# Fourier layers: 64-row products, transposes, 64x64 tiles and two rings of four banks

## What was changed

The transforms are split: `by_image` multiplies the 64 rows of one image by a 64 by 128 part of the matrix, and `by_channel` does the same for the 64 rows of one channel; each writes two PSUM banks. `to_real` keeps full-height products. Planes are turned with `transpose` instead of a product with the identity. `cat` is laid out with the channel innermost, so that two rows of all 64 channels are turned at once, and the last mixing becomes twelve 64x64 products of 256 columns for each piece, where it had three 128x128 ones of 512. ScalarE's and VectorE's banks become one ring of four each; forward and inverse alternate their two halves in four steps. VectorE's addition of one result becomes two of 256 elements.

```diff
-        cat = sb("cat", [P, 64, SIDE])
+        cat_rows = sb("cat", [P, SIDE, 64])
+        cat = cat_rows[:, :, :].rearrange("p h c -> p c h")
...
-        front_act_ps = ps("front_act_ps", [P, 2, 512])
-        front_vec_ps = ps("front_vec_ps", [P, 2, 512])
-        back_act_ps = ps("back_act_ps", [P, 2, 512])
-        back_vec_ps = ps("back_vec_ps", [P, 2, 512])
+        act_ps = ps("act_ps", [P, BANKS, 512])
+        vec_ps = ps("vec_ps", [P, BANKS, 512])
...
+            def to_write_two(self, i, name, j):
+                m = self.after(i, name, j)
+                nc.tensor.wait_ge(self.free, max(m - BANKS + 2, 0))
+                return self.banks[:, m % BANKS:m % BANKS + 2, :]
...
-            def to_half_way(ring, i, name, j):
-                read(ring, i, name, j, half_way[:, 2 * j:2 * j + 2, :].rearrange("p a n -> p (a n)"))
+            def to_half_way(i, name, j):
+                q, image = divmod(j, 2)
+                read(i, name, j, half_way[:, 4 * q:4 * q + 4, :].rearrange("p m (r i n) -> p i (m r) n", r=2, i=2)[:, image],
+                     view=lambda b: b.rearrange("p (m n) -> p m n", n=SIDE))
...
+            def by_image(i, name, q, planes, f):
+
+                banks = act_ring.to_write_two(i, name, 2 * q)
+                for m in range(4):
+                    for r, plane in enumerate(planes):
+                        for image, rows in enumerate(HALVES):
+                            ins = pe.matmul(banks[:, image, P * m:P * m + P], plane[rows, 2 * m:2 * m + 2, :].rearrange("p c h -> p (c h)"),
+                                            trans[rows, f, r, :].rearrange("p (c i n) -> p i c n", c=2, i=2)[:, image],
+                                            start=(r == 0), stop=(r == len(planes) - 1))
+                            if m == 3 and r == len(planes) - 1:
+                                ins.then_inc(act_made, 1)
+
+            def by_channel(i, name, q, f):
+
+                pe.wait_ge(act_free, act_ring.after(i, name, 2 * q + 2))
+                banks = vec_ring.to_write_two(i, name, 2 * q)
+                for m in range(4):
+                    for r in range(2):
+                        for a, rows in enumerate(HALVES):
+                            ins = pe.matmul(banks[:, a, P * m:P * m + P], half_way[rows, 4 * q + m, P * r:P * r + P],
+                                            trans[rows, f, r, :].rearrange("p (c i n) -> p i c n", c=2, i=2)[:, a],
+                                            start=(r == 0), stop=(r == 1))
...
             def forward(i):
...
-                for j in range(8):
-                    bank = front_act.to_write(i, "forward", j)
-                    for a in range(2):
-                        c = G + 4 * j + 2 * a
-                        ins = pe.matmul(bank[:, 256 * a:256 * a + 256], first[:, c:c + 2, :],
-                                        trans[:, FRFT if j < 4 else FFT, 0, :], start=True, stop=True)
-                    ins.then_inc(front_act_made, 1)
...
+                for step in range(5):
+                    if step < 4:
+                        by_image(i, "forward", step, (first[:, G + 8 * step:G + 8 * step + 8, :],), FRFT if step < 2 else FFT)
+                    if step:
+                        by_channel(i, "forward", step - 1, FRFT if step < 3 else FFT)
...
-                    ins = pe.matmul(bank[:, P * b:P * b + P], block_of(plane, 4 * half + b), ident[:, :], start=True, stop=True)
+                    ins = pe.transpose(bank[:, P * b:P * b + P], block_of(plane, 4 * half + b), ident[:, :])
...
             def final(i):
...
-                        for r in range(8):
-                            for im in (slice(0, 64), slice(64, 128)):
-                                ins = pe.matmul(bank[im, 64 * r:64 * r + 64], cat[:, :, 8 * j + r], ident[:, im],
-                                                start=True, stop=True)
+                        for m in range(4):
+                            ins = pe.transpose(bank[:, P * m:P * m + P],
+                                               cat_rows[:, 8 * j + 2 * m:8 * j + 2 * m + 2, :].rearrange("p k c -> p (k c)"), ident[:, :])
...
                         for t in range(TILES):
-                            pe.matmul(back_vec.to_write(i, "final", 3 * (j - 1) + t), conv2[:, t * P:t * P + P],
-                                      cat_t[:, 512 * (j - 1):512 * j], start=True, stop=True).then_inc(back_vec_made, 1)
+                            banks = vec_ring.to_write_two(i, "final", 6 * (j - 1) + 2 * t)
+                            for k, rows in enumerate(HALVES):
+                                for h, to in enumerate(HALVES):
+                                    image, o = divmod(2 * t + h, 3)
+                                    at = CH * k + 64 * o
+                                    ins = pe.matmul(banks[to, k, 0:256], conv2[rows, at:at + 64], turned[rows, image], start=True, stop=True)
+                                ins.then_inc(vec_made, 1)
...
-                    dve.scalar_tensor_tensor(out=again_at(b)[:, t, :], in0=back_vec.to_read(dve, i, "final", m),
-                                             scalar=out_bias[:, t:t + 1], in1=again_at(b)[:, t, :],
-                                             op0=ALU.add, op1=ALU.add).then_inc(back_vec_read, 1)
+                    rows = again_at(b)[:, t, :].rearrange("p (a k n) -> p k a n", a=4, k=2)
+                    for k in range(2):
+                        dve.scalar_tensor_tensor(out=rows[:, k], in0=vec_ring.to_read(dve, i, "final", 2 * m + k)[:, 0:256]
+                                                 .rearrange("p (a n) -> p a n", a=4), scalar=out_bias[:, t:t + 1], in1=rows[:, k],
+                                                 op0=ALU.add, op1=ALU.add).then_inc(vec_free, 1)
```

More of the change, by code:

```diff
@@ L533, in fourier_layer @@
     MASKED_IN = range((SIDE - SQUARE) // 2 // HB, ((SIDE + SQUARE) // 2 - 1) // HB + 1)
[L535 to L541, removed]
+    BANKS = 4
+    ACT_ORDER = [(0, "conv1", 8), (0, "forward", 8), (1, "conv1", 8), (0, "turned", 10), (0, "phase", 4), (0, "turned_s", 2),
+                 (0, "inverse", 8), (1, "forward", 8), (0, "final", 8), (1, "turned", 10), (1, "phase", 4), (1, "turned_s", 2),
+                 (1, "inverse", 8), (1, "final", 8)]
+    VEC_ORDER = [(0, "forward", 8), (0, "spatial", 2), (0, "fourier", 2), (0, "magnitude", 4), (0, "inverse", 6),
+                 (1, "forward", 8), (0, "final", 48), (1, "spatial", 2), (1, "fourier", 2), (1, "magnitude", 4), (1, "inverse", 6),
+                 (1, "final", 48)]
     LUTS, CALCS = 14, 19
@@ L637, in fourier_layer, with __init__ @@
         class Ring:
-            def __init__(self, banks, jobs, made, read):
-                self.banks, self.jobs, self.made, self.read = banks, jobs, made, read
-                self.total = sum(jobs.values())
+            def __init__(self, banks, order, made, free):
+                self.banks, self.made, self.free = banks, made, free
+                self.first, self.count, n = {}, {}, 0
+                for i, name, jobs in order:
+                    self.first[i, name], self.count[i, name] = n, jobs
+                    n += jobs
@@ L642, in after @@
             def after(self, i, name, j=0):
-                return i * self.total + place(self.jobs, name) + j
+                return self.first[i, name] + j
             def end(self, i, name):
-                return self.after(i, name, self.jobs[name])
+                return self.first[i, name] + self.count[i, name]
             def to_write(self, i, name, j):
-                m = place(self.jobs, name) + j
-                nc.tensor.wait_ge(self.read, i * self.total + max(m - 1, 0))
-                return self.banks[:, m % 2, :]
@@ new lines, in to_write @@
+                nc.tensor.wait_ge(self.free, max(m - BANKS + 1, 0))
+                return self.banks[:, m % BANKS, :]
+            def to_write_two(self, i, name, j):
+                m = self.after(i, name, j)
+                nc.tensor.wait_ge(self.free, max(m - BANKS + 2, 0))
+                return self.banks[:, m % BANKS:m % BANKS + 2, :]
+            def to_read(self, eng, i, name, j):
+                m = self.after(i, name, j)
+                eng.wait_ge(self.made, m + 1)
+                return self.banks[:, m % BANKS, :]
@@ L663, in _, with to_read_two @@
+            def to_read_two(self, eng, i, name, j):
+                m = self.after(i, name, j)
+                eng.wait_ge(self.made, m + 2)
+                return self.banks[:, m % BANKS:m % BANKS + 2, :]
+        act_ring = Ring(act_ps, ACT_ORDER, act_made, act_free)
+        vec_ring = Ring(vec_ps, VEC_ORDER, vec_made, vec_free)
         @block.sync
@@ L675, in load_again @@
                 if b >= 2 and not before:
-                    sp.wait_ge(back_vec_made, back_vec.end(i, "inverse"))
+                    sp.wait_ge(vec_made, vec_ring.end(i, "inverse"))
                 elif raw_out is not None and before:
@@ L704, in _ @@
```

(152 more changed lines are left out.)

62 lines of the change are left out of this document (22 added, 40 removed).

## What the kernel has to compute

```python
x1 = _c1x1(x, conv1_w)                                   # 192 -> 48 channels
x_0, x_05, x_1 = x1[:, :16], x1[:, 16:32], x1[:, 32:48]
Fre = _frft2d(x_05.astype(C64), angle)                   # a matrix product along W, then along H
mag, pha = jnp.abs(Fre), jnp.angle(Fre)
mag_out = _c1x1(_c3x3(mag * mask1, mag_s_w, mag_s_b) * mask1 + _c1x1(mag * mask2, mag_f_w, mag_f_b) * mask2, mag_w, mag_b)
pha_out = _c1x1(pha, pha_w, pha_b)
ifrft = jnp.abs(_frft2d(jax.lax.complex(mag_out * jnp.cos(pha_out), mag_out * jnp.sin(pha_out)), -angle))
fre = jnp.fft.rfft2(x_1)
mo = _c1x1(jnp.abs(fre), conv_1_w, conv_1_b)
po = _c1x1(jnp.angle(fre), conv_1_w, conv_1_b)
x_1o = jnp.fft.irfft2(jax.lax.complex(mo * jnp.cos(po), mo * jnp.sin(po)), s=(H, W))
x_0o = _c1x1(x_0, conv_0_w, conv_0_b)
return _c1x1(jnp.concatenate([x_0o, ifrft, x_1o], axis=1), conv2_w)   # 48 -> 192 channels
```

## The kernel as it stood

| | before |
|---|---|
| median of 3 runs (lowest to highest) | 2764.45 us (2758.4 to 2816.14) |
| profiled execution | 2759.8 us |
| its span on the slowest core (core 4) | 2758.0 us |
| spans of the eight cores | 2739.5 to 2758.0 us |
| mean granted TensorE clock of the eight cores | 0.900 to 0.908 |
| PE (TensorE) busy | 2143.0 us, 78% of the span |
| DVE (VectorE) busy | 2097.5 us, 76% |
| ACT (ScalarE) busy | 1627.4 us, 59% |

### Its profile

One profiled execution on the slowest core, in us unless ns is written; L12 is line 12 of the kernel. 1 busy time (PEld: TensorE's weight loads), 2 busy tenths in 40 slices (PEclk: granted clock), 3 DMA queues, 4 the chain that ended last, 5 costly groups with the idle time before them and its releaser, 6 DMA issues. The chain is left out here.

```text
span 2758.0 us, 62269 instructions; the slowest of 8 cores (2739.5 to 2758.0 us)
## 1 busy us (share of the span) xinstructions
PE 2143.0 (78%) x25996; PEld 1548.9 (56%) x25996; DVE 2097.5 (76%) x4388; ACT 1627.4 (59%) x2493; POOL 399.2 (14%) x915
## 2 busy tenths in 40 slices
PE   3899999999999997769886553627676637777988
PEld 3799999999999653667664211212211212366766
DVE  5899989999888356544744999998999997554553
ACT  4999999999999121253222656655666664343431
POOL 2444444444443000000000000000000000000000
PEclk9999999999999998889997877868887878898999
DMA  8777777777775432500624000030212126530234
GB/s 276 233 241 237 237 233 241 237 237 238 231 237 174 145 141 83 175 1 12 232 92 148 0 31 34 27 111 16 80 54 76 57 102 201 189 105 1 81 103 160
DMA packets 117160, 379.80 MB, mean 138 GB/s; under 512 B 10256, under 2 KB 23184, under 8 KB 114064
## 3 DMA queue, kind: packets, MB, share of 16 engines
q1 hardware_dynamic: 109968, 363.24, 39.8%
q10 hardware_dynamic: 6912, 12.59, 1.2%
HBM read 312.44 MB, written 63.36 MB: 136 GB/s over the span
## 5 line engine op out<-in xcount | busy, mean ns | idle before, releaser
L273 ACT ACTIVATE stat_patches<-stat_patches,stat_shift,stat_rstd 128x384 f32<-128x384 f32 x1024 | 635.2, 692 | 85.0 <-POOL stat_shift L259 84.6
L412 DVE BATCH_NORM_STATS2 stat_raw<-stat_patches 64x6 f32<-64x384 f32 x1024 | 489.7, 536 | 24.1 <-DMA stat_patches<-patches 24.0
L302 PE MATMUL stat_conv_ps<-stat_patches,held 128*64 128x64 f32 x12288 | 416.0, 225 | 10.4 <-issue 5.6
L302 PEld LDWEIGHTS stat_conv_ps<-stat_patches,held 128*64 128x64 f32 x12288 | 386.2, 139 | 16.0 <-issue 6.7
L319 PE MATMUL stat_gram_ps<-stat_y 128*128 128x129 f32 x2048 | 296.7, 287 | 0.0
L319 PEld LDWEIGHTS stat_gram_ps<-stat_y 128*128 128x128 f32 x2048 | 247.8, 191 | 17.4
L1437 ACT ACTIVATE wkv_own<-wkv_gap,wkv_col 128x512 f32<-128x512 f32 x96 | 69.2, 721 | 264.7 <-DVE wkv_gap L1680 259.3
L279 ACT ACTIVATE stat_y<-stat_conv_ps 128x384 f32<-128x384 f32 x256 | 217.5, 850 | 7.2 <-PE stat_conv_ps L302 6.9
L446 DVE COPY stat_y<-stat_conv_ps 128x384 f32<-128x384 f32 x256 | 210.8, 824 | 7.3 <-PE stat_conv_ps L302 7.3
L1702 DVE TENSOR_TENSOR_SCAN wkv_past<-wkv_own,wkv_past,wkv_gap 128x512 f32<-128x512 f32 x168 | 214.7, 1278 | 0.0
L257 POOL TENSOR_TENSOR stat_rstd<-stat_var,stat_half 128x8 f32<-128x8 f32 x128 | 212.9, 1663 | 10.7
(11 more groups left out here) (271 smaller groups left out, 4340.7 us busy)
## 6 DMA issues: line engine op xcount, KB each, us to landing
stat_patches<-patches SPq DMA_DIRECT2D x256, 768.0 KB, 4.7
f_again<-after SPq DMA_DIRECT2D x24, 768.0 KB, 5.5
held<-after SPq DMA_DIRECT2D x20, 768.0 KB, 8.9
after<-wkv_h ACTq DMA_DIRECT2D x48, 256.0 KB, 2.0
wkv_h_again<-after SPq DMA_DIRECT2D x16, 768.0 KB, 6.1
after<-f_again SPq DMA_DIRECT2D x12, 768.0 KB, 5.7
out<-f_again SPq DMA_DIRECT2D x12, 768.0 KB, 5.2
held<-L_toeplitz SPq DMA_DIRECT2D x1, 6144.0 KB, 24.4
```

Source lines behind the costliest of these rows:

```text
L273: ins = act.activation(at, at, ACT.Relu, bias=shift[:, n // 2 % 2, k:k + 1], scale=rstd[:, n // 2 % 2, k:k + 1])
L302: ins = pe.matmul(conv_ps[64 * image:64 * image + 64, b % BANKS, PATCHES * c:PATCHES * (c + 1)], toeplitz[:, CHUNK * (s % CHUNKS) + GROUP ...
L412: ins = dve.bn_stats(raw[:, s % 2, image * JOBS + g, :], patches[0:64, s % BUFFERS, image, GROUP * g:GROUP * (g + 1), :].rearrange("p c n ...
```

## A guess before measuring

TensorE was taken to bound the Fourier layers' transforms; gains of 33, 10, 8 and 3 us make 54 a layer, 108 in all, cut to 85 off 2764: 2680 us, 8 in 10 between 2635 and 2725.

## On the chip

Run time went down by 2.7%.

The changed kernel takes 2689.52 us (median of 4 runs, 2681.69 to 2777.19) against 2764.01 us before; the ratio is 0.9728, 95% interval 0.968 to 0.9776. Some executions of several kernels were disturbed (a die at a lower clock, and a longer time); comparisons leave them out.

A forecast was written before the change was run, and what follows sets the result against it.

The forecast's parts named there:

- Forward and inverse transforms: Both Fourier layers: overlapping row halves take forward from 21.5 to 13.5 us, inverse 24.6 to 16; 33 us a layer.
- Turning the planes with transposes: First ten plane turns: true transposes and four banks take 11.95 us to 7; 10 us a layer.
- The last mixing: Second pair: TensorE busy 44.07 of 49.7 us; overlap and cheap transposes give 42, gain 8; first pair gains 3.
- The last mixing of the first pair: Inside 56 us, follows a chain of stores and loads on two buffers: a gain of 3 us.
- The sum: Gains of 54 us a layer, 108 in both Fourier layers, of which 85 were taken off 2764 us.
- output statistics and a lower clock: Losses to statistics in the first Fourier layer and a lower clock as TensorE idles: 108 us cut to 85.

## Review

### Why the prediction was right in size, and where it missed

**The main cause.** The transforms of the Fourier layers were bound by TensorE, and 64-row products of two images or two channels run at the same time on the two halves of the array. Putting the full-height block-diagonal products back, and nothing else, took the kernel from 2689.5 to about 2746 us and returned 58.5 of the 74.3 us that the two layers had gained. Running the same 64-row products one half after the other took it to 2742 us, and one inverse transform from 12.1 to 19.1 us at full clock. So it is the overlap that pays, not the shorter products or the deeper rings: 32 instructions take 1.79 us in alternation, where the two products of a pair start 0.01 us apart, and one takes 0.11 us behind another on the same rows. The Trainium skill, "TensorEngine Tiling (Array Packing)", section "Key Properties", says that different tiles can load weights and multiply in parallel; the trace agrees, 3.45 / 1.79 = 1.9 for equal columns.

**Forward and inverse transforms: 33 us a layer were expected from overlapping halves,** 31.8 were measured. The inverse gained 9.6 us a pair instead of 8.6, forward about 6.3 instead of 8. VectorE, busy 15.78 of 17.40 us, holds the first forward, because it normalises the next images ahead of its reads; the prediction had named only TensorE there.

**Turning the planes with transposes: 10 us a layer were expected,** the two mixings gained 5. The turns themselves went from 11.95 to 6.87 us in the first mixing, as forecast. What the prediction left out of this term is the granted clock: also in the first mixing, sixteen instructions of the magnitude mixing took 3.79 us at a clock of 0.50 (1.2 GHz), after 5.3 us in which TensorE had been busy for 1.09, where before the change they had taken 2.07 at 1.00. No run puts the plane turns back alone, so that their share and that of the rings of four banks are not separated.

**The last mixing: 8 us a layer were expected for the second pair and 3 for the first. This is the step that failed.** The prediction said that the last mixing of the second pair was held by TensorE, busy 44.07 of 49.7 us, and that the DMA at 214 GB/s, close behind, still left 8 us. The first half was right: before the change VectorE waited there 28.1 us for TensorE's products and never for a reload. But what stood behind TensorE left nothing. TensorE's work fell to 24.42 us, and the stage lost 0.2 us in the first layer and 2.0 in the second. Now it was held by the chain of store, reload and addition on four buffers (7.52 + 5.75 us, then the next store), with VectorE waiting 16.2 us for reloads. It was a chain of waits and not a bandwidth: with buffers of their own for the last four pieces the stage fell from 50.0 and 45.6 us to 39.7 and 29.1, the same bytes moved at a mean of 326 GB/s, and the kernel took 2661.4 us.

The last mixing of the first pair, which runs beside the polar step of the second, grew by 0.6 and 2.3 us. The prediction had seen its chain of stores and loads on two buffers and allowed a gain of 3 us all the same. That this chain holds it was read from the trace; no run changed it.

With the last mixing alone put back into the changed kernel the time was 2677.4 us, the layers together 8.7 us shorter, so this part cost time. By the chain of waits, its half-filled banks make TensorE wait for VectorE at the end of the first pair's last mixing; that is argued, as the same run put back the turns and the additions too. The Trainium skill, "TensorEngine Tiling (Array Packing)", section "Gotcha 1: PSUM Pressure", has different row tiles write different banks; here that makes six half-filled banks of three results, in a ring of four.

**The sum.** 54 us a layer became 37. The prediction deducted 23 us from 108 for output statistics and a lower clock, and this came near the shortfall of 34 partly by luck: about 23 us of the shortfall are the last mixing and about 10 the mixings with their plane turns, while the layer with the statistics gained only 1.3 us less than the other (36.5 against 37.8).

### What to carry to other kernels

Where a block-diagonal product keeps TensorE full at full clock, split it by rows and let neighbours in the queue alternate between the halves; without the alternation 7.0 of the 9.6 us that an inverse gained were lost. Before making an engine faster in a stage that also loads and stores, look at the DMA rate in slices and follow one buffer round. Slices that alternate between near zero and near 400 GB/s say that the mean is no bandwidth limit, but not what the limit is: they went up and down between 0 and 412 GB/s before the change too, while TensorE held the stage. Which chain holds it is read from the waits, and if it is store and reload, more buffers shorten it. Tiles that fill banks by halves shorten a ring, which can cost more than the tiles give.

### What was not expected of the hardware

The new layout of `cat` puts its elements 64 apart, and writing it became slower on three engines. In the kernel after, groups of instructions (busy us, mean ns):

```profile
L753 ACT ACTIVATE f_cat<-f_planes 128x1024 f32<-128x1024 f32 x2 | 3.9, 1928 | 3.2 <-DVE f_planes L1187 3.2
...
L1184 DVE COPY f_cat<-f_vec_ps 128x512 f32<-128x512 f32 x4 | 4.2, 1050 | 6.4 <-PE f_vec_ps L973 6.4
...
L737 POOL TENSOR_TENSOR f_cat<-f_saved,f_zero 128x1024 f32<-128x1024 f32 x2 | 5.8, 2905 | 120.4 <-PE f_act_ps L996 120.3
```

Before, they took 1056, 691 and 2024 ns. And one core's DMA reached 413 GB/s in single slices of final(1).
